# Cross attention: value blocks of 64 columns, two heads at a time in the two halves of TensorE's columns

### Which function is being tuned?

```python
qh = q.reshape(B, h, dq, Lq)      # h = 8 heads, dq = 32 channels, L = 512
kh = k.reshape(B, h, dq, Lk)
vh = v.reshape(B, h, dv, Lk)
qk = jnp.einsum('bhdq,bhdl->bhql', qh, kh) * scale
sm = jax.nn.softmax(qk, axis=-1)
ret = jnp.einsum('bhql,bhdl->bhdq', sm, vh)
x = _layernorm(x + gamma * ret.reshape(B, Dv, Lq), axis=-1)
```

### Which lines change?

The stationary block of a head has 64 columns: 32 with values and 32 of ones. A pair of heads consists of heads 0 and 2, then 1 and 3; the first of them writes PSUM partitions 0 to 63, the second 64 to 127. The tiles of a pair alternate between its two heads, key block by key block, and every odd slot weighs two tiles at once. The split key blocks are 0 and 2 in place of 0 and 1, which leaves the split tiles in the same slots. The copies of the sums go in pieces of 32 partitions: four for each pair in place of two of 64. The zero columns are gone, and with them 16 of the 24 memsets at the start. The amount of weighing matmuls is the same.

```diff
+    def head_and_tile(j):
+
+        return j // PAIR + 2 * (j % 2), j % PAIR // 2
+
+    def is_split(lt):
+        return lt % 2 == 0
+
+    def split_no(j):
+        return (j // PAIR) * (PAIR // 2) + j % PAIR // 4 * 2 + j % 2
...
         def weigh(u, j):
-            h, lt = divmod(j, LT)
-            first, last = j % PAIR == 0, j % PAIR == PAIR - 1
-            if j == 0:
+
+            if j % 2 == 0:
+                return
+            lt = head_and_tile(j)[1]
+            both = [(j - 1, head_and_tile(j - 1)[0]), (j, head_and_tile(j)[0])]
+            first, last = lt == 0, lt == LT - 1
+            if j == 1:
                 pe.wait_ge(s_vlo, u + 1)
...
-            bank = pv[h // 2]
-            if lt < LTS:
-                n = h * LTS + lt
-                pe.wait_ge(s_wlo, TILES * u + n + 1)
-                hi, lo = w_hi[:, n % W_RING, :], w_lo[:, n % W_RING, :]
-                nc.tensor.matmul(bank[:], vT_hi[:, u, lt, h, :], hi, start=first, stop=False)
-                nc.tensor.matmul(bank[:], vT_hi[:, u, lt, h, :], lo, start=False, stop=False)
-                nc.tensor.matmul(bank[h * DQ:(h + 1) * DQ, :], vT_lo[:, u, lt, h, :], hi, start=False,
-                                 stop=False).then_inc(s_wd, 1)
+            bank = pv[j // PAIR]
+            if is_split(lt):
+                pe.wait_ge(s_wlo, TILES * u + split_no(j) + 1)
+                for part, w in enumerate((w_hi, w_lo)):
+                    for i, h in both:
+                        nc.tensor.matmul(bank[h // 2 * HALF:(h // 2 + 1) * HALF, :],
+                                         vT_hi[:, u, lt // 2, h].rearrange("p e d -> p (e d)"),
+                                         w[:, split_no(i) % W_RING, :], start=(first and part == 0), stop=False)
+                for i, h in both:
+                    nc.tensor.matmul(bank[h * DQ:(h + 1) * DQ, :], vT_lo[:, u, lt // 2, h, :],
+                                     w_hi[:, split_no(i) % W_RING, :], start=False, stop=False).then_inc(s_wd, 1)
             else:
                 pe.wait_ge(s_exp, SLOTS * u + j + 1)
-                ins = nc.tensor.matmul(bank[:], vT[:, u, lt - LTS, h, :], wgt[:, h % 2, lt, :], start=first, stop=last)
-                ins.then_inc(s_pv if last else s_wd, 1)
+                for i, h in both:
+                    ins = nc.tensor.matmul(bank[h // 2 * HALF:(h // 2 + 1) * HALF, :],
+                                           vT[:, u, lt // 2, h].rearrange("p e d -> p (e d)"), wgt[:, i % 2, lt, :],
+                                           start=False, stop=last)
+                    ins.then_inc(s_pv if last and i == j else s_wd, 1)
...
-                        mine = slice(pair * HALF, (pair + 1) * HALF)
-                        others = slice((1 - pair) * HALF, (2 - pair) * HALF)
-                        nc.scalar.activation(val[mine, :], pv[pair][mine, :], ACT.Copy)
-                        nc.scalar.activation(wsum[others, :], pv[pair][others, :], ACT.Copy).then_inc(s_vc, 1)
+                        for h in (pair, pair + 2):
+                            mine = slice(h * DQ, (h + 1) * DQ)
+                            sums = slice((h ^ 1) * DQ, ((h ^ 1) + 1) * DQ)
+                            nc.scalar.activation(val[mine, :], pv[pair][mine, :], ACT.Copy)
+                            ins = nc.scalar.activation(wsum[sums, :], pv[pair][sums, :], ACT.Copy)
+                        ins.then_inc(s_vc, 1)
...
         for h in range(HU):
-            for q in range(HU):
-                if q != h:
-                    for v in (vT, vT_hi):
-                        nc.gpsimd.memset(v[:, :, :, h, q * DQ:(q + 1) * DQ], 1.0 if q == (h + HU // 2) % HU else 0.0)
+            for v in (vT, vT_hi):
+                nc.gpsimd.memset(v[:, :, :, h, 1 - h % 2, :], 1.0)
```

More of the change, by code:

```diff
@@ L1155, in cross_phase @@
     X_ROWS, C_ROWS = (HI, HI, LO), (HI, LO, HI)
-    vT = sb("vT", [P, UNITS, LT - LTS, HU, P])
-    vT_hi = sb("vT_hi", [P, UNITS, LTS, HU, P], F16)
+    vT = sb("vT", [P, UNITS, LT - LTS, HU, 2, DQ])
+    vT_hi = sb("vT_hi", [P, UNITS, LTS, HU, 2, DQ], F16)
     vT_lo = sb("vT_lo", [P, UNITS, LTS, HU, DQ], F16)
@@ L1295, in scores_T @@
         def scores_T(u, j):
-            h, lt = divmod(j, LT)
+            h, lt = head_and_tile(j)
             if j == 0:
@@ L1313, in weigh @@
             if first:
-                after(pe, s_vc, 2 * (u - 1) + h // 2 + 1)
-            bank = pv[h // 2]
-            if lt < LTS:
-                n = h * LTS + lt
-                pe.wait_ge(s_wlo, TILES * u + n + 1)
-                hi, lo = w_hi[:, n % W_RING, :], w_lo[:, n % W_RING, :]
-                nc.tensor.matmul(bank[:], vT_hi[:, u, lt, h, :], hi, start=first, stop=False)
-                nc.tensor.matmul(bank[:], vT_hi[:, u, lt, h, :], lo, start=False, stop=False)
-                nc.tensor.matmul(bank[h * DQ:(h + 1) * DQ, :], vT_lo[:, u, lt, h, :], hi, start=False,
-                                 stop=False).then_inc(s_wd, 1)
+                after(pe, s_vc, 2 * (u - 1) + j // PAIR + 1)
+            bank = pv[j // PAIR]
[9 more added lines that the diff above has]
+                                     w_hi[:, split_no(i) % W_RING, :], start=False, stop=False).then_inc(s_wd, 1)
             else:
                 pe.wait_ge(s_exp, SLOTS * u + j + 1)
-                ins = nc.tensor.matmul(bank[:], vT[:, u, lt - LTS, h, :], wgt[:, h % 2, lt, :], start=first, stop=last)
-                ins.then_inc(s_pv if last else s_wd, 1)
+                for i, h in both:
[3 more added lines that the diff above has]
+                    ins.then_inc(s_pv if last and i == j else s_wd, 1)
         def step(s, slots):
@@ L1380, in copy_values @@
             for h in range(HU):
-                at = slice(h * DQ, (h + 1) * DQ)
-                nc.scalar.activation(vT_hi[:, u, :, h, at], tiles[:, 0:LTS, h, :], ACT.Copy)
-                ins = nc.scalar.activation(vT[:, u, :, h, at], tiles[:, LTS:, h, :], ACT.Copy)
+                nc.scalar.activation(vT_hi[:, u, :, h, h % 2, :], tiles[:, 0::2, h, :], ACT.Copy)
+                ins = nc.scalar.activation(vT[:, u, :, h, h % 2, :], tiles[:, 1::2, h, :], ACT.Copy)
             ins.then_inc(s_vT, 1)
         def exponential(u, j):
-            h, lt = divmod(j, LT)
+            lt = head_and_tile(j)[1]
             if j % PAIR == PAIR - 1:
@@ L1392, in exponential @@
             act.wait_ge(s_scT, SLOTS * u + j + 1)
[L1393 to L1397, removed]
+            if is_split(lt) and u < ROUNDED_BY_VECTOR:
+                nc.scalar.activation(w_hi[:, split_no(j) % W_RING, :], scoreT[j % 2][:], ACT.Exp, scale=SCALE)
+            nc.scalar.activation(wgt[:, j % 2, lt, :], scoreT[j % 2][:], ACT.Exp, scale=SCALE).then_inc(s_exp, 1)
         def step(s, slots):
@@ L1450, in gpsimd @@
         pool.wait_ge(s_pkz, 1)
[L1451 to L1455, removed]
+        for odd in range(2):
+            mine = pick[:].rearrange("p (k e) -> p k e", e=2)[:, :, odd]
+            nc.gpsimd.affine_select(out=mine, in_=mine, compare_op=ALU.not_equal, fill=1.0, base=-DQ * (1 - odd),
+                                    pattern=[[-HALF, HU // 2]], channel_multiplier=1).then_inc(s_pk, 1)
         def ctx_low(u):
@@ L1467, in weights_low @@
         def weights_low(u, j):
-            h, lt = divmod(j, LT)
-            n = h * LTS + lt
+            lt, n = head_and_tile(j)[1], split_no(j)
             pool.wait_ge(s_exp, SLOTS * u + j + 1)
             if u >= ROUNDED_BY_VECTOR:
-                pool.wait_ge(s_whi, HU * LTS * (u - ROUNDED_BY_VECTOR) + n + 1)
-            nc.gpsimd.tensor_tensor(w_lo[:, n % W_RING, :], wgt[:, h % 2, lt, :], w_hi[:, n % W_RING, :],
+                pool.wait_ge(s_whi, TILES * (u - ROUNDED_BY_VECTOR) + n + 1)
+            nc.gpsimd.tensor_tensor(w_lo[:, n % W_RING, :], wgt[:, j % 2, lt, :], w_hi[:, n % W_RING, :],
                                     ALU.subtract).then_inc(s_wlo, 1)
@@ L1478, in step @@
                 u, j = weights_at(s, i)
-                if has(u) and j % LT < LTS:
+                if has(u) and is_split(head_and_tile(j)[1]):
                     weights_low(u, j)
@@ L1494, in values_low @@
             for h in range(HU):
-                ins = nc.vector.tensor_tensor(vT_lo[:, u, :, h, :], tiles[:, 0:LTS, h, :],
-                                              vT_hi[:, u, :, h, h * DQ:(h + 1) * DQ], ALU.subtract)
+                ins = nc.vector.tensor_tensor(vT_lo[:, u, :, h, :], tiles[:, 0::2, h, :],
+                                              vT_hi[:, u, :, h, h % 2, :], ALU.subtract)
             ins.then_inc(s_vlo, 1)
@@ L1506, in weights_high @@
         def weights_high(u, j):
-            h, lt = divmod(j, LT)
             dve.wait_ge(s_exp, SLOTS * u + j + 1)
-            nc.vector.tensor_copy(w_hi[:, (h * LTS + lt) % W_RING, :], wgt[:, h % 2, lt, :]).then_inc(s_whi, 1)
+            nc.vector.tensor_copy(w_hi[:, split_no(j) % W_RING, :],
```

(3 more changed lines are left out.)

### What did one profiled run look like?

The page is one execution under the profiler, slowest core; times in us unless marked ns, Lnnn a source line. Parts: engine busy times, 40 slices in busy tenths (PEclk is TensorE's granted clock), DMA queues, the critical chain, the costliest instruction groups (busy, mean ns, idle before and its releaser), DMA issues.

```text
span 541.8 us, 7557 instructions; the slowest of 8 cores (534.7 to 541.8 us)
## 1 busy us (share of the span) xinstructions
PE 427.5 (79%) x2512; PEld 218.5 (40%) x2512; DVE 436.9 (81%) x814; ACT 311.3 (57%) x648; POOL 286.9 (53%) x300
## 2 busy tenths in 40 slices
PE   1569775998889789988875646798789698999881
PEld 0234442554445345543444222233334254667540
DVE  1568797989979888786978777987999879697973
ACT  2447837568286474745556203476678476767661
POOL 9232637455464374654635531442466478675872
PEclk9988988899899789998996758598999799999997
DMA  7735035340323402105003000260000000000001
GB/s 184 196 97 119 28 97 147 68 116 21 90 66 117 117 11 79 50 0 108 0 2 99 0 0 1 83 176 0 1 1 1 0 1 1 2 1 2 20 21 39
DMA packets 16699, 29.32 MB, mean 54 GB/s; under 512 B 1804, under 2 KB 8332, under 8 KB 16532
## 3 DMA queue, kind: packets, MB, share of 16 engines
q1 hardware_dynamic: 16660, 28.83, 20.1%
HBM read 25.66 MB, written 3.16 MB: 53 GB/s over the span
## 4 chain that ended last, share of the span: by engine, by line
DVE 45%; PE 29%; POOL 8%; issue 7%; ACT 5%; DMA 4%; SPq 0%; POOLq 0%; DVEq 0%; ACTq 0%
PE bank L327 8%; POOL a_rno L627 5%; DVE r_raw L727 5%; DVE r_w L691 5%; PE bank L1699 4%; DVE c_mx L1503 3%; DVE a_ssq L716 3%; PE bank L1710 3%; DVE r_qk L733 3%; PE bank L1326 2%; PE bank L410 2%; PE bank L1285 2%; DVE r_w L1079 2%; DVE r_qk L735 2%; DVE r_out L777 2%
## 5 line engine op out<-in xcount | busy, mean ns | idle before, releaser
L327 PE MATMUL bank<-r_w,r_x_parts 128*128 128x512 f16 x576 | 146.8, 409 | 9.4 <-DVE r_w L691 7.9
L327 PEld LDWEIGHTS bank<-r_w,r_x_parts 128*128 128x128 f16 x576 | 57.2, 103 | 80.4 <-issue 17.6
L627 POOL TENSOR_TENSOR a_rno<-a_ssq,a_neg_half 128x8 f32<-128x8 f32 (+1 forms) x32 | 47.5, 1486 | 76.4 <-DVE a_ssq L719 76.4
L1473 POOL TENSOR_TENSOR r_v<-r_scores,r_v 128x512 f16<-128x512 f32 x32 | 43.9, 1377 | 50.7 <-ACT r_scores L1397 38.6
L410 PE MATMUL bank<-r_wo,r_out_t 128*128 128x512 f16 x192 | 48.8, 407 | 5.0 <-DVE r_out_t L710 5.0
L1503 DVE TENSOR_REDUCE c_mx<-bank 128x1 f32<-128x512 f32 x64 | 42.2, 683 | 11.8 <-PE bank L1285 11.5
L1699 PE MATMUL bank<-r_ctx,r_w 128*128 128x256 f16 x352 | 45.6, 272 | 5.2 <-DVE r_wo L1870 3.7
L727 DVE TENSOR_TENSOR r_raw<-r_raw,a_rno 128x512 f32<-128x512 f32 x32 | 34.9, 1092 | 16.9 <-POOL a_rno L630 16.5
L691 DVE SCALAR_TENSOR_TENSOR r_w<-r_stage,r_w 128x256 f16<-128x256 f32 x64 | 35.0, 602 | 14.1 <-ACT r_w L486 14.1
L1397 ACT ACTIVATE r_scores<-bank 128x512 f32<-128x512 f32 x64 | 37.2, 591 | 15.5 <-PE bank L1303 15.4
L635 POOL TENSOR_TENSOR r_scores<-r_scores 128x512 f16<-128x512 f32 x30 | 40.3, 1365 | 3.5 <-ACT r_scores L523 3.5
(11 more groups left out here) (182 smaller groups left out, 986.8 us busy)
## 6 DMA issues: line engine op xcount, KB each, us to landing
r_stage<-in_w_qg SPq DMA_DIRECT2D x16, 384.0 KB, 4.7
r_stage<-in_w_kv SPq DMA_DIRECT2D x16, 384.0 KB, 4.7
r_stage<-in_w_o SPq DMA_DIRECT2D x16, 256.0 KB, 2.7
r_stacks<-c_parts_d SPq DMA_DIRECT2D x12, 128.0 KB, 2.7
r_stage<-in_gate_up_packed SPq DMA_DIRECT2D x2, 704.0 KB, 7.5
r_wo<-in_down_scales SPq DMA_DIRECT2D x1, 1408.0 KB, 14.4
xs<-in_x SPq DMA_DIRECT2D x2, 512.0 KB, 7.9
r_ctx<-in_ctx SPq DMA_DIRECT2D x4, 256.0 KB, 5.6
```

Of the source, the lines that this page charges most:

```text
L327: ins = nc.tensor.matmul(pp[t][:], xT[a][:, kt, b * T + t * P:b * T + (t + 1) * P], w[k % 2][:, c, kt, kind * 512:(kind + 1) * 512], start ...
L627: nc.gpsimd.tensor_tensor(r, ssq[:, j, 0:heads], neg_half[:, 0:heads], ALU.pow).then_inc(s_pow, 1)
L1473: nc.gpsimd.tensor_tensor(w_lo[:, n % W_RING, :], wgt[:, h % 2, lt, :], w_hi[:, n % W_RING, :], ALU.subtract).then_inc(s_wlo, 1)
```

### How long did it take before?

| | before |
|---|---|
| median of 3 runs | 545.8 us (541.74 to 547.71) |
| the profiled execution's own time | 541.8 us span (slowest core, core 2) |
| spans of the 8 cores | 534.7 to 541.8 us |
| granted clock, mean of each core | 0.906 to 0.922 |
| TensorE busy | 427.5 us, 79% |
| VectorE busy | 436.9 us, 81% |
| ScalarE busy | 311.3 us, 57% |
| GpSimd busy | 286.9 us, 53% |
| chain that ended last | VectorE 45%, TensorE 29%, GpSimd 8% |
| fp32 weighing matmuls (L1326), 64 instructions | 36.9 us busy |

### What was expected?

TensorE and VectorE were taken to limit the cross attention by turns. Of 13 us less TensorE time about 40%, 5 us, pays; less some 0.5 us for copies, that makes 4.5 us less: 541 us, between 532 and 552.

### What happened to the run time?

Run time went up by 1.8%.

| | before | after |
|---|---|---|
| median | 545.4 us (4 runs, 541.74 to 547.71) | 553.65 us (4 runs, 552.79 to 557.2) |
| ratio, 95% interval | | 1.0184 (1.0124 to 1.0245) |
| spans of the 8 cores, profiled execution | 534.7 to 541.8 us | 543.1 to 551.5 us |
| TensorE, ScalarE busy on the slowest core | 427.5, 311.3 us | 438.4, 320.4 us |

A forecast was written before the change was run, and what follows sets the result against it.

The forecast's parts named there:

- The overlap of the two halves: Cross attention, TensorE: pairs of tiles in two column halves overlap, the fp32 pair only in its middle two; 18 us saved.
- weight loads that narrow blocks expose: Cross attention, TensorE: narrow blocks may expose weight loads; 5 us taken off the 18 us, leaving 13 us.
- The share of it that pays: Cross attention: about 40% of the 13 us lies where TensorE ends the wait, so 5 us.
- The copies: ScalarE: 16 more copies of the sums at 591 ns, 9.5 us, mostly in idle time; some 0.5 us reach the end.
- The rival that was named: Cross attention: no overlap, 64-column matmuls expose 0.1 us over 128 starts; with copies about 554 us; slower by over 1%: 0.18.
- The clock: TensorE in the cross attention: the 13 us less were counted at full clock; no fall was claimed.
- The memsets and the order of the tiles: Fewer memsets at the kernel's start weigh little; no term was given for the order of the tiles.

### Why was the prediction wrong?

The forecast was 541 us, 4.5 us faster, and the kernel took 553.65, 1.8% slower (1.2% to 2.4%). The main cause of the outcome is the finer copies on ScalarE. The new layout of the two heads makes ScalarE copy each pair's sums in four pieces of 32 partitions in place of two of 64, and a piece takes 588 ns, as one of 64 did (591). The kernel before with nothing but these finer copies took 554.94 us, 2.2% more (1.4% to 3.0%); the changed kernel with two copies for each pair took 547.05 us, within 0.6% of before. In that kernel the second copy writes over the first pair's results, and its copies take 2 us less than those of the kernel before; all other parts of the change are in it, and together they moved nothing that could be measured.

**The overlap of the two halves: right, and larger than forecast.** The prediction counted 18 us of TensorE time saved (its terms, 16 times 1.16, make 18.6), less 5 for weight loads that narrow blocks expose. The trace shows 1.01 us for a pair of fp32 tiles in place of 1.72, and 0.88 for a pair of split tiles in place of 1.68, with some 0.1 us more ahead of each: about 21 us saved at full clock. The fp32 pair was expected to overlap only in the middle of its four instructions; it overlapped wholly: with every tile in a slot of its own, one fp32 tile of 64 columns took 1.01 us and one split tile 0.87, as long as a pair of them. The Trainium skill, page "TensorE: Matmul & The Clock Gate", section "Measured speedup vs the span model", gives 2.38 times the speed for three column tiles of 32 columns at once; this trace agrees in kind: two fp32 tiles of 64 columns take the 1.01 us of one, 2.0 times the speed. Against blocks of 128 columns it is 1.72 / 1.01 = 1.7 times.

**The share of it that pays: wrong.** This is one of the two steps that failed. The prediction had 13 us less on TensorE, of which 40%, 5 us, was to lie where TensorE ends the wait. The 40% was a guess from the busy times of TensorE and VectorE, which were nearly equal (103.86 and 105.05 of 120 us), and was read from no wait. The kernel before with every transposed score computed twice, 14 us more for TensorE, took 0.9992 of its time (0.9957 to 1.0027), and TensorE's busy time in the stretch rose from 116.80 to 127.47 of 135 us on core 0: it had the room. Less work gives nothing back there either: in the changed kernel with two copies for each pair, TensorE was busy 107.38 us and the time stayed that of before. In that kernel part of the saving is also paid back in clock, 0.85 on the mean of the cores where it was 0.94. How much of the saving the clock takes, and how much VectorE's own pace (busy 121.85 us of 135 on the mean of the cores, as 121.94 before), was not separated.

**The copies: right in amount, wrong in where they fall.** This is the step that decided. The prediction found 16 more copies at 591 ns, 9.5 us, and put them "mostly in its idle time", because ScalarE was busy only 57% of the span; it let 0.5 us reach the end. Nearly all of it reached the end: the two kernels with these copies, the changed one and the one before with nothing else changed, lost 10.3 and 8.6 us of the cores' mean span, where 16 copies are 9.5. A busy share says nothing of what stands behind an instruction in its queue. ScalarE works in order, and behind the copies stand the exponentials of the next tiles and the evictions of the feed-forward block: at one such place the next eviction started 2.40 us after the first copy in place of 1.21, and VectorE idled 2.40 us ahead of its own half in place of 0.19. Where the time is lost can be followed by a mark in each unit of four heads: the start of the matmuls that spread the inverses of its weight sums. Two pairs are copied ahead of unit 0's mark and six between the marks of units 0 and 3. At 1.2 us for each pair that makes 2.4 and 7.2 us, 9.6 in all. Measured, on the mean of the cores, were 2.2 and 8.0 us in the changed kernel, 2.4 and 6.2 in the kernel before with fine copies, 4.8 and 6.0 with full-width blocks in pairs, and 5.4 and 4.2 with one tile a slot, each with nothing behind the last mark (71.7 us in every kernel). So the whole fits, with 8.6 to 10.8 us, and in two of the four kernels the split does not; what else moves the first mark by up to 3 us was not looked into.

The Trainium skill, page "ScalarE: Activation LUTs", section "Rules for kernel authors", budgets about 0.3 us for an instruction whose bias is a pointer operand, plus 0.83 ns for each element. For 512 elements that is an estimate of 0.72 us. The copies here have no bias and took 0.588 us, so the two are not the same case. The rule goes by elements and not by partitions, and there the trace agrees: a copy takes 588 to 592 ns (medians on core 0) with 32, 64 or 128 partitions.

**The rival that was named: near the measured time by luck.** It gave 554 us, for the case that the halves do not overlap and each narrow matmul exposes its weight load by 0.1 us, 128 times. At the forecast's own share of 40% that and the copies come to some 551 us, so 554 counts more of it. The halves do overlap. The exposed loads are real where a narrow tile stands alone: 1.01 us in place of 0.86 for an fp32 tile, with 0.09 more ahead of it. But they cost nothing in the end. With every tile in a slot of its own, so that nothing overlaps and the 64-column blocks and the fine copies stay, the kernel took 1.0161 of before (1.0126 to 1.0196), no more than with the overlap.

**The clock: not foreseen, and not the cause.** The prediction counted at full clock. The clock from 345 to 480 us fell from 0.94 to 0.81 on the mean of the cores, and the trace of after suggests at first that this is the reason for the loss. With full-width blocks in pairs, where only the 32-column products still overlap, the loss stayed (1.0187 of before) at a clock of 0.89; with one tile a slot it stayed (1.0161) at 0.94, the clock of before. And the fine copies alone, in the kernel before, lowered the clock to 0.90.

**The memsets and the order of the tiles:** the prediction gave the first little and the second nothing. Sixteen memsets fewer ended GpSimd's start 4 us sooner, and its first task of the attention still waited for VectorE and started at 25.90 us where it had at 25.78. No run had the order of the heads alone, but the changed kernel with two copies for each pair holds it and took the time of before.

### What carries over to other kernels?

The cost of such a copy does not fall with its partitions. A layout that cuts one copy into two by partitions doubles it, and that has to be charged at full length wherever a consumer stands behind it in the same queue, however idle the engine is on average. Before work is taken off an engine, it is cheap to put work on: where 14 us more cost nothing, as here, 14 us less are unlikely to bring much, and here they brought nothing. And a fallen clock beside a loss needs its own experiment: here the delays by themselves took it from 0.94 to 0.90.

### What did the runs show of the hardware?

- Copies from PSUM to SBUF of all 128 partitions start 0.48 us apart (449.02, 449.50, 449.98 us), those of 32 partitions 0.58 to 0.62 us (453.05 to 455.45 us), at nearly the same length. It is the piece ahead that loses the overlap: behind an instruction of 128 partitions even a piece of 32 starts after 0.48 us (452.57 to 453.05), and behind a piece of 32 even a whole eviction starts only after 0.62 (454.83 to 455.45). What in the piece causes it was not tried.
- In the changed kernel four cores had a clock of 0.79 to 0.81 from 60 to 210 us, far ahead of the code that was changed. Core 3, and core 0 beside it:

```profile
60.00:210.00 150.00, 140.39 (x857) 71.40 (x855) 132.11 (x249) 93.21 (x214) 81.35 (x76) 0.81 0.30 81
```

```profile
60.00:210.00 150.00, 126.93 (x868) 67.15 (x869) 132.19 (x252) 93.30 (x214) 81.37 (x75) 0.93 0.28 83
```

  The number of matmuls done in the stretch is about the same, and core 1, at 0.94 there, has a span of 550.9 us against 551.5 of core 3, so this does not carry the result. It is a steady level and not a mixture of 1.2 and 2.4 GHz: 24 matmuls of 512 columns follow each other 0.263 us apart on core 3 (101.21 to 107.51 us), where the row of the clock has 0.81, and 0.216 us apart on core 1 (102.12 to 107.30 us), where it has 1.00. Its cause is open. The Trainium skill, page "TensorE: Matmul & The Clock Gate", section "Seeing it yourself", tells of a peak-current limit that takes a whole die to 13/16 of the clock, which is 0.81. The number agrees here, but cores 2 and 3 showed it while cores 0 and 1 of the same die stood at 0.93 and 0.94.
